# Gate and up of two feature tiles from the un-normalised x2, normalised afterwards

### What does this kernel compute?

```python
def _ada_rmsnorm(x, time_emb, weight, w1, b1, w2, b2):
    h = jax.nn.silu(time_emb @ w1 + b1)
    scale, shift = jnp.split(h @ w2 + b2, 2, axis=-1)
    norm = x * jax.lax.rsqrt(jnp.mean(x * x, axis=-1, keepdims=True) + EPS)
    return norm * weight * (1.0 + scale[:, None, :]) + shift[:, None, :]
...
x = x + attn @ wo + bo
nx = _ada_rmsnorm(x, time_emb, w_norm2, t2_w1, t2_b1, t2_w2, t2_b2)
gate = jax.nn.gelu(nx @ w_gate, approximate=False)
ff = gate * (nx @ w_up) @ w_down
return x + ff
```

### What was edited?

For the first two feature tiles (EARLY = 2) gate and up are products with ux, which is x2 times the scale column by feature, split into high and low, with no norm and no shift in it. Since the inverse norm depends on the token alone, it is multiplied into the results; the shift's share of each result, a column made of 48 one-column matmuls, is added after that (for gate in the GELU's bias). ux lies where v was, inv_all where a part of rope was. The products stand in four parts, one for each tile of ux, with the sums of squares, the broadcast and the column for the shift between and behind them. The squares are folded into one tile on VectorE before the sum. The third feature tile is the first that reads nx. The output projection moves to banks 0 to 3. The splits of weight group 2 come after the first two tiles and before the third.

```diff
@@ -134,7 +135,7 @@
     n = uses.index(("probs", *block_probs(FOUR_BANKS)[0]))
     count, at = [0] * BANKS, {}
     for i, use in enumerate(uses):
-        k = i % BANKS if i < n else (i - n) % (BANKS - 2)
+        k = i % BANKS if i < n else 2 + (i - n) % (BANKS - 2)
         at[use] = (k, count[k])
         count[k] += 1
     return at, count
@@ -226,11 +227,14 @@
         stage_qkvo = [attn_flat[:, m * 2 * KT * D:(m + 1) * 2 * KT * D].bitcast(F32) for m in range(2)]
         stage_qkvo += [stage[3][:, 0:KT * D], osb[:, :, :].rearrange("p t d -> p (t d)")]
         x2_squares = osb[:, :, :]
+        ux = v[:, :, :, :].rearrange("p t i c -> p (t i c)")[:, 0:KT * D].bitcast(F16).rearrange("p (q k s) -> p q k s", q=2, k=KT)
+        inv_all = rope[:, 0, :]
+        shift16, ff_bias = sb("shift16", [P, 2, KT], F16), sb("ff_bias", [P, 2 * EARLY])
 
         pairs = [ctx.enter_context(nc.psum_tensor(f"pair{k}", [P, 2, 512], F32)) for k in range(3)]
         ring = [ctx.enter_context(nc.psum_tensor(f"ring{k}", [P, 512], F32)) for k in range(2)]
         bank = [pairs[k // 2][:, k % 2, :] for k in range(6)] + [ring[k][:, :] for k in range(2)]
-        wo_bank = [bank[4], bank[5], bank[0], bank[1]]
+        wo_bank = bank[0:4]
         gu_bank = bank[4:8]
 
 
@@ -537,8 +543,7 @@
                 pe.wait_ge(ot_lo, k + 1)
                 pe.wait_ge(w_lo, 4 * KT)
                 if k == 0:
-                    n = (4, 5, 0, 1)[m]
-                    pe.wait_ge(bank_free[n], BANK_USES[n])
+                    pe.wait_ge(bank_free[m], BANK_USES[m])
                 for p, q in PARTS:
                     mm = nc.tensor.matmul(wo_bank[m], wqkvo[:, 3, p, k, m * P:(m + 1) * P], nx[:, q, k, :],
                                           start=(k == 0 and p + q == 0), stop=(k == KT - 1 and (p, q) == PARTS[-1]))
@@ -584,18 +589,46 @@
             for m in range(KT):
                 project_output(m, KT - 1).then_inc(wo_done, 1)
 
-            for n in (2, 3):
+            for n in (4, 5):
                 pe.wait_ge(bank_free[n], BANK_USES[n])
             pe.wait_ge(o_copied, H)
             pe.wait_ge(den_turn, H)
             pe.wait_ge(ring_free[1], RING_USES[1])
-            sums = [bank[2], bank[3], bank[6], bank[7]]
-            for k in range(KT):
-                pe.wait_ge(squared, 2 * KT + k + 1)
-                for t in range(TT):
-                    mm = nc.tensor.matmul(sums[t][:, 0:1], x2_squares[:, k, t * P:(t + 1) * P], ones[:, 0:1], start=(k == 0), stop=(k == KT - 1))
+
+            def early_features(k):
+
+                pe.wait_ge(ux_lo, k + 1)
+                for f in range(EARLY):
+                    for u in "gu":
+                        n, c = GU[(u, f)][0], "gu".index(u)
+                        pe.wait_ge(g_lo, c + 1)
+                        for p, q in PARTS:
+                            mm = nc.tensor.matmul(gu_bank[n], wgu[:, 0, p, c, k, f * P:(f + 1) * P], ux[:, q, k, :],
+                                                  start=(k == 0 and p + q == 0), stop=(k == KT - 1 and (p, q) == PARTS[-1]))
+                        if k == KT - 1:
+                            mm.then_inc(gu_filled[n], 1)
+
+            def early_biases():
+
+                pe.wait_ge(shift_split, 2)
+                for i, (f, c) in enumerate((f, c) for f in range(EARLY) for c in range(2)):
+                    for k in range(KT):
+                        for p, q in PARTS:
+                            mm = nc.tensor.matmul(bank[0][:, TT + i:TT + i + 1], wgu[:, 0, p, c, k, f * P:(f + 1) * P], shift16[:, q, k:k + 1],
+                                                  start=(k == 0 and p + q == 0), stop=(k == KT - 1 and (p, q) == PARTS[-1]))
+                mm.then_inc(bias_summed, 1)
+
+            early_features(0)
+            early_features(1)
+            pe.wait_ge(x2_set, KT)
+            pe.wait_ge(folded, 3 * (KT - 1))
+            for t in range(TT):
+                mm = nc.tensor.matmul(bank[0][:, t:t + 1], x2_squares[:, 0, t * P:(t + 1) * P], ones[:, 0:1], start=True, stop=True)
             mm.then_inc(ssq_done, 1)
-            broadcast(2, bank[2])
+            early_features(2)
+            broadcast(2, bank[1])
+            early_features(3)
+            early_biases()
 
             def gate_or_up(u, f, ks=range(KT)):
                 k, before = GU[(u, f)]
@@ -619,18 +652,20 @@
                 if f < FT - 1:
                     mm.then_inc(down_done, 1)
 
-            for f in range(FT + 2):
-                if f == 0:
+            for f in range(EARLY, FT + 2):
+                if f == EARLY:
 
                     for k in range(KT):
                         pe.wait_ge(nx_lo, KT + k + 1)
                         for u in "gu":
-                            gate_or_up(u, 0, [k])
+                            gate_or_up(u, f, [k])
                 elif f < FT:
                     gate_or_up("g", f)
                     gate_or_up("u", f)
-                if f >= 2:
-                    down(f - 2)
+                if f == EARLY:
+                    pe.wait_ge(inv_copied, 1)
+                    pe.wait_ge(bias_set, 2)
+                down(f - 2)
 
         @block.scalar
         def _(act):
@@ -790,12 +827,30 @@
             output_high(KT - 1)
             for c in range(1, 3):
                 group_high(1, c)
-            squares(2, x2T, lambda k: act.wait_ge(x2_set, k + 1))
             act.wait_ge(mod_step, 5)
-            modulate(1)
+
+            def scaled_high(k):
+                act.wait_ge(x2_set, k + 1)
+                nc.scalar.activation(ux[:, 0, k, :], x2T[:, k, :], ACT.Copy, scale=y[:, 1, k:k + 1]).then_inc(ux_hi, 1)
+
+            def x2_square(k):
+                nc.scalar.activation(x2_squares[:, k, :], x2T[:, k, :], ACT.Square).then_inc(squared, 1)
+
+            scaled_high(0)
+            scaled_high(1)
+            x2_square(0)
+            x2_square(1)
+            for k in range(2, KT):
+                scaled_high(k)
+                x2_square(k)
 
             def gelu(f):
                 k, before = GU[("g", f)]
+                if f < EARLY:
+                    act.wait_ge(gate_scaled, f + 1)
+                    act.wait_ge(bias_set, 2)
+                    nc.scalar.activation(gact[:, f, :], gact[:, f, :], ACT.Gelu, bias=ff_bias[:, 2 * f:2 * f + 1]).then_inc(gelu_done, 1)
+                    return
                 act.wait_ge(gu_filled[k], before + 1)
                 if f >= 2:
                     act.wait_ge(gated, f - 1)
@@ -809,7 +864,20 @@
                     act.wait_ge(down_done, f - 2)
                 nc.scalar.copy(hT[:, 0, f % 3, :], hf[:, f % 2, :]).then_inc(h_hi, 1)
 
-            for f in range(FT):
+            act.wait_ge(bcast_done, 3)
+            act.wait_ge(normed, KT + 1)
+            nc.scalar.copy(inv_all, bank[1]).then_inc(inv_copied, 1)
+            modulate(1, [0])
+            gelu(0)
+            modulate(1, [1])
+            gelu(1)
+            modulate(1, [2])
+            h_high(0)
+            modulate(1, [3])
+            h_high(1)
+            for f in range(EARLY, FT):
+                for g, c in splits_at(0) + splits_at(1) if f == EARLY else []:
+                    group_high(g, c)
                 gelu(f)
                 h_high(f)
                 for g, c in splits_at(f):
@@ -840,7 +908,8 @@
                 dve.wait_ge(squared, i * KT + k + 1)
                 if k > 1:
                     dve.wait_ge(folded, i * (KT - 1) + k - 1)
-                nc.vector.tensor_tensor(x2T[:, 0, :], x2T[:, 0, :], x2T[:, k, :], ALU.add).then_inc(folded, 1)
+                sq = x2T if i < 2 else x2_squares
+                nc.vector.tensor_tensor(sq[:, 0, :], sq[:, 0, :], sq[:, k, :], ALU.add).then_inc(folded, 1)
 
             def token_sums(i, sums, eps):
 
@@ -927,25 +996,29 @@
                     nc.vector.scalar_tensor_tensor(out=wqkvo[:, m, 1, q, :], in0=stage_qkvo[m][:, q * D:(q + 1) * D], scalar=W_SCALE,
                                                    in1=wqkvo[:, m, 0, q, :], op0=ALU.mult, op1=ALU.subtract).then_inc(w_lo, 1)
 
+            def normal(n, k):
+                if k >= 2:
+                    dve.wait_ge(nx_lo, n * KT + k - 1)
+                src, by_feature, op, inv_ps = ((xT, emb[:, KT + k:KT + k + 1], ALU.add, bank[5]), (x2T, y[:, 1, k:k + 1], ALU.mult, inv_all if k else bank[1]))[n]
+                nc.vector.scalar_tensor_tensor(out=y32[:, k % 2, :], in0=src[:, k, :], scalar=by_feature, in1=inv_ps,
+                                               op0=op, op1=ALU.mult).then_inc(normed, 1)
+
+            def normal_low(n, m):
+                dve.wait_ge(nx_hi, n * KT + m + 1)
+                if n == 0:
+                    ins = nc.vector.tensor_tensor(nx[:, 1, m, :], y32[:, m % 2, :], nx[:, 0, m, :], ALU.subtract)
+                else:
+                    ins = nc.vector.scalar_tensor_tensor(out=nx[:, 1, m, :], in0=y32[:, m % 2, :], scalar=y[:, 1, KT + m:KT + m + 1],
```

(103 more changed lines are left out.)

### What did one profiled run look like?

The page is one execution under the profiler, slowest core; times in us unless marked ns, Lnnn a source line. Parts: engine busy times, 40 slices in busy tenths (PEclk is TensorE's granted clock), DMA queues, the critical chain, the costliest instruction groups (busy, mean ns, idle before and its releaser), DMA issues.

```text
span 311.8 us, 3727 instructions; the slowest of 8 cores (308.9 to 311.8 us)
## 1 busy us (share of the span) xinstructions
PE 278.9 (89%) x1396; PEld 137.9 (44%) x1396; DVE 174.6 (56%) x272; ACT 140.0 (45%) x220; POOL 12.4 (4%) x26
## 2 busy tenths in 40 slices
PE   0279959999999998999998579999999999999995
PEld 0179933446444443222324524444444444444442
DVE  0285979898999569752367483634343434341113
ACT  1533857452416657679687053433333333331110
POOL 0002100000000001020100200000000000000000
PEclk9999999997799999999999659999999999999999
DMA  6999998199910330007505505053200000000003
GB/s 111 324 347 314 336 299 243 38 122 123 123 19 2 78 141 12 7 0 212 210 1 202 202 2 202 0 204 112 90 2 0 1 2 0 0 0 2 0 0 135
DMA packets 8272, 32.86 MB, mean 105 GB/s; under 512 B 1184, under 2 KB 4896, under 8 KB 6176
## 3 DMA queue, kind: packets, MB, share of 16 engines
q1 hardware_dynamic: 8256, 32.64, 37.7%
HBM read 27.92 MB, written 1.05 MB: 93 GB/s over the span
## 4 chain that ended last, share of the span: by engine, by line
PE 62%; DVE 10%; issue 9%; DMA 9%; ACT 5%; SPq 3%; POOLq 1%; POOL 1%; ACTq 0%; DVEq 0%
PE ring L410 20%; PE pair L410 14%; PE pair L615 13%; PE ring L532 7%; DMA mods_w<-in_t 6%; DVE mx L992 4%; PE pair L500 3%; PE pair L502 2%; DMA attn_area<-qhl 2%; PE pair L451 1%; SPq L297 1%; PE ring L418 1%; DVE attn_area L888 1%; ACT osb L756 1%; DVE y L1024 1%
## 5 line engine op out<-in xcount | busy, mean ns | idle before, releaser
L410 PE MATMUL pair<-nx,attn_area 128*128 128x512 f16 x192 | 45.6, 397 | 2.4 <-DVE nx L946 2.4
L615 PE MATMUL pair<-hT,attn_area 128*128 128x512 f16 x192 | 43.7, 379 | 0.0
L992 DVE TENSOR_REDUCE mx<-pair 128x1 f32<-128x512 f32 x64 | 39.3, 684 | 7.3 <-PE pair L500 7.1
L410 PE MATMUL ring<-nx,attn_area 128*128 128x512 f16 x192 | 42.7, 379 | 0.0
L749 ACT ACTIVATE probs<-pair 128x512 f32<-128x512 f32 x64 | 33.1, 604 | 2.6 <-PE pair L502 2.4
L532 PE MATMUL ring<-probs,v 128*64 128x512 f32 x128 | 31.0, 604 | 2.0 <-ACT osb L756 2.0
L410 PEld LDWEIGHTS pair<-nx,attn_area 128*128 128x128 f16 x192 | 19.4, 102 | 27.3 <-issue 3.8
L615 PEld LDWEIGHTS pair<-hT,attn_area 128*128 128x128 f16 x192 | 18.8, 98 | 22.6
L410 PEld LDWEIGHTS ring<-nx,attn_area 128*128 128x128 f16 x192 | 18.8, 98 | 22.7
L410 PE MATMUL ring<-nx,wqkvo 128*128 128x512 f16 x96 | 24.0, 415 | 3.3 <-DVE nx L944 3.1
L810 ACT CAST hT<-qb 128x512 f16<-128x512 f32 x16 | 9.9, 620 | 32.9 <-DVE qb L1086 32.9
(11 more groups left out here) (123 smaller groups left out, 328.1 us busy)
## 6 DMA issues: line engine op xcount, KB each, us to landing
mods_w<-in_gud SPq DMA_DIRECT2D x4, 1536.0 KB, 8.4
mods_w<-in_t SPq DMA_DIRECT2D x1, 3072.0 KB, 14.4
attn_area<-qhl SPq DMA_DIRECT2D x24, 128.0 KB, 6.7
stage<-in_gud SPq DMA_DIRECT2D x2, 1536.0 KB, 8.2
probs<-in_gud SPq DMA_DIRECT2D x2, 1536.0 KB, 7.3
probs<-in_w_proj SPq DMA_DIRECT2D x4, 512.0 KB, 10.0
mods_w<-in_t SPq DMA_DIRECT2D x1, 2048.0 KB, 19.3
attn_area<-in_wqkvo SPq DMA_DIRECT2D x2, 1024.0 KB, 22.7
```

Of the source, the lines that this page charges most:

```text
L410: mm = nc.tensor.matmul(ps, lhs(p, k), rhs(q, k), start=(k == 0 and p + q == 0), stop=(k == KT - 1 and (p, q) == PARTS[-1]))
L615: mm = nc.tensor.matmul(bank[m], wdn[:, f // GF % 4, p, f % GF, m * P:(m + 1) * P], hT[:, q, f % 3, :], start=(f == 0 and p + q == 0), sto ...
L992: nc.vector.tensor_reduce(mx[:, h, t:t + 1], bank[n], AX_X, ALU.max).then_inc(bank_free[n], 1)
```

### What were the times without the change?

| | |
|---|---|
| time, median of 2 (312.53 to 312.83) | 312.68 us |
| profiled execution, its own time | 313.57 us |
| its span, slowest core (cores 308.9 to 311.8) | 311.8 us |
| PE busy | 278.9 us (89%) |
| DVE busy | 174.6 us (56%) |
| ACT busy | 140.0 us (45%) |
| POOL busy | 12.4 us (4%) |

### What was predicted before the run?

TensorE was taken to set the end from the first gate product, with VectorE pacing from the broadcast to near 195 to 197 us. The first down product starting 3 to 4.5 us earlier, 3.5 subtracted, gave 309.2 us, range 305.8 to 312.9.

### Did it help?

Faster: a run takes 0.83% less time than it did.

| | before | after |
|---|---|---|
| time, median (runs) | 312.83 us (11) | 310.14 us (12) |
| ratio, 95% interval | | 0.9917 (0.9896 to 0.9939) |
| profiled execution's span, slowest core | 311.8 us | 307.4 us |
| first residual to first down product, eight cores | 31.04 to 31.07 us on six, 29.99 and 30.03 on two | 27.81 to 27.84 us |
| broadcast, 8 matmuls, in the chain of waits | 2.06 us | 1.05 us |

A forecast was written before the change was run, and what follows sets the result against it.

The forecast's parts named there:

- whatever brings the first down product forward ends the kernel earlier: First down product, at 199.66 us before: starting it earlier ends the kernel earlier, as what follows it is unchanged.
- TensorE sets the end from the first gate product on: From 181.09 us the chain of waits holds almost nothing but TensorE, 7.77 us for each feature tile.
- The first stretches: From scaled x2, split by 170.5 us, to broadcast ending at 180.5 to 181.5, last part and biases at 184.5 to 186.
- the 1.99 put in: Inverse norm, between squares and broadcast: counted at 1.99 us in the forecast sum.
- about 10 us of products would fill the gap: TensorE's wait for the norm: filled with 48 products needing no norm, 10.4 us at 5.18 per 24.
- the first 24 products would no longer run at half clock: First gate and up products: the slow clock, 8.21 us for 24 against 5.18 for the next, leaves the path.
- 15 operations of 0.7 us and two weight splits, 13 us: VectorE from the broadcast to the first low part of h: it sets the pace, with 13 us of work.
- waits added that were neither named nor worked out: On top of VectorE's 13 us after the broadcast: unspecified waits, putting the end near 195 to 197 us.
- The forecast of 3 to 4.5 us for the down product: First down product: starts some 3 to 4.5 us earlier than 199.66 us, not the 10 the moved work suggests.
- 3.5 were subtracted: Whole kernel: 3.5 us taken off the time for the earlier first down product, giving 309.2 us.
- The rival: TensorE while VectorE paces: half clock stretches products by 3 to 4 us, time stays 312.9 us; no separate chance given.
- 30 had been put in the sum: The 48 added one-column products on TensorE: 30 ns each, about 1.5 us.

### Why was the prediction right, and which step of it was off?

The main cause: the change is faster because the stage, the time from the start of x2 (the residual after attention) to the first down product, shrank from 31.05 to 27.82 us, on a path behind which nothing moved. It is faster by so little because what the moved products of the first two tiles lead to was ready no sooner: TensorE had done them at 183.47 us, but h (gate times up, what the down product reads) of the first tile came out of a chain through ScalarE and VectorE that let the first down product start only at 195.17 us. With the same work in another order (a tile of nx, the normalised x2, ahead of a cast on ScalarE, a weight split behind the two low parts on VectorE) that time fell by 2.53 us more, to 25.29, and the kernel to 307.94 us.

Point by point:

- That whatever brings the first down product forward ends the kernel earlier held: from its start to the end it was 112.3 us before and 112.2 after. That TensorE sets the end from the first gate product on held for the kernel before alone: in the change VectorE and ScalarE set it for the 11.70 us from the last early product to the first down product. The first stretches came as forecast: counted from the first residual, the broadcast ended after 12.3 us (forecast 12.1 to 13.1) and the shift's column after 16.1 (16.1 to 17.6). The inverse root took 1.04 us and not the 1.99 put in.
- That about 10 us of products would fill the gap and the first 24 products would no longer run at half clock held too: the wait ahead of the first product fell from 12.66 to 2.54 us, and the granted clock was 1.00 up to 184 us. What the prediction did not draw from it is how much of the gain this is. In the kernel before, with filler products alone and no work moved, the first 24 products took 5.66 us instead of 8.21, the broadcast came sooner, and the time was 309.57 us, a ratio of 0.9893 (0.985 to 0.9936) to the kernel before, beside the change's 0.9917 (0.9896 to 0.9939); from x2 to the first down product it took 27.66 us, the change 27.82. So the moved products, as the change places them, bought nothing on top of the clock that they kept; with the order of work changed, the stage of 25.29 us is 2.37 us below that of the fillers.
- The step that was off is the term "15 operations of 0.7 us and two weight splits, 13 us", with waits added that were neither named nor worked out, 1.5 to 2.5 us by its own figures. From the broadcast to the first low part of h it took 14.5 us (179.72 to 194.23), the lower edge of that sum. But VectorE's own work was 11.7 us of it, since the operations came at about 0.66 us, and it was idle for 2.8 us, 0.62 for the shift's column and 0.88 and 1.31 for ScalarE. So the work was put too high and the waits too low, and that the two nearly cancelled is luck. ScalarE's order was left out of the sum: a table load of 1.28 us, the GELU and the shift for the second tile of nx, and a cast of h ahead of the shift for the fourth. With the table load moved to an idle place the stage fell by 0.73 us.
- The forecast of 3 to 4.5 us for the down product was met at its lower end, with 3.2 us on six cores and 2.2 us on the two whose clock had fallen later in the kernel before. The time moved by 2.6 us where 3.5 were subtracted. Why it moved by 0.6 us less than the stage on six of the cores isn't shown; the start of the stage alone scatters by 1.5 to 1.9 us over the cores of a profile.
- The rival, that the clock would fall while VectorE paces and take 3 to 4 us back, came true in its condition and not in its price. On four of the eight cores the clock of the change did fall, on the one shown to 0.80 and 0.50 between 184 and 188 us; on the other four it stayed at 1.00, and the stage was the same, 27.82 and 27.83 us. With fillers that held it at 1.00 on all cores the stage was 27.82 us too.

On the table load, the Trainium skill (ScalarE: Activation LUTs, What ACT_TABLE_LOAD costs) gives about 1283 ns for the load and about 1380 ns more for a drain. The trace agrees on the load, with 1.28 us; here the GELU started 1.29 us after the load did, with ScalarE idle for 2.03 us ahead, so of a drain it shows nothing.

### What carries over to other kernels?

Where an engine waits and its clock falls, first measure what fillers in the gap are worth: here they gave 3.4 us of the stage, and moving 10 us of work gave 3.2. Work moved into a gap helps only if its results are then used sooner, so follow the result through every engine to the first instruction on the path, and look there for a table load, a cast or an unrelated weight split that stands in front of it in program order. Judge such changes by the stretch between two fixed instructions too, which repeated within 0.03 us over the cores of each changed kernel here, where whole runs differed by over one.

### What did the runs show of the hardware?

The same 128x4 power on GpSimd took 1.04 us in the change and 1.95 us in the kernels where VectorE's weight splits ran at the same time. Timeline after, with the split ahead of it:

```profile
174.87 2.36 DVE L1117 SCALAR_TENSOR_TENSOR attn_area<-mods_w,attn_area 128x1024 f16<-128x1024 f32 x2
...
177.37 1.04 POOL L372 TENSOR_TENSOR inv<-ssq,half 128x4 f32<-128x4 f32 x1 [27.00 <-DVE ssq L919]
```

and of the kernel before with fillers, with the splits beside it:

```profile
173.17 3.48 DVE L1052 SCALAR_TENSOR_TENSOR attn_area<-mods_w,attn_area 128x1024 f16<-128x1024 f32 x3
173.34 1.95 POOL L366 TENSOR_TENSOR inv<-ssq,half 128x4 f32<-128x4 f32 x1 [23.11 <-DVE ssq L858]
```

The Trainium skill (GPSIMD Engine Reference, 8. Key points) says that GpSimd shares its SBUF interfaces with VectorE, and that they contend when VectorE's instruction has two SBUF inputs, as these splits have. The two durations agree with it; no run here tried it by itself.

The 48 one-column products of the shift took 1.19 us in the chain, 25 ns each, where 30 had been put in the sum. In the trace the last starts 1.18 us behind the first, 25.1 ns from start to start. The Trainium skill (TensorE: Matmul & The Clock Gate, Wait — 56ns, not 53.3ns?) states that the distance between starts does not go below about 25 ns, and the trace agrees.

The clock of the kernel before fell while the rows show PE busy: from 172 to 174 us it was 2.00 of 2.00 us busy and the granted clock was 0.82, then 0.50, which is the lower of its two levels, 1.2 GHz. What it did then were the 32 one-column products of the sums:

```profile
172.00:174.00 2.00, 2.00 (x16) 1.94 (x15) 0.12 (x1) 0.00 (x0) 0.00 (x0) 0.82 0.00 0
```

So it was on six of the eight cores; on the other two the clock fell only when TensorE had stood idle behind them. In the change it did 512-column products in that place, and the clock was 1.00.
